# Two pairs of rank stages merged, and one more group stored by halves, in a low-rank conditioned layer

## The diff under test

The rank stages of rounds 3 and 4 run back to back, ahead of the finish stage of round 2, and those of rounds 5 and 6 ahead of the finish stage of round 4. Odd rounds now use the second half of the bank `pz`. Both rounds of a pair are announced to VectorE at the pair's end. Group 14 is stored as two units, instead of whole; group 15 was stored by units already.

```diff
+WHOLE = G - 2
...
-            for g in range(G - AHEAD, LAST):
+            for g in range(G - AHEAD, WHOLE):
                 store(g)
-            for u in range(2 * LAST, UNITS):
+            for u in range(2 * WHOLE, UNITS):
                 unit, lo, hi = unit_of(u)
                 at = unit % 2 * BANK
                 sp.wait_ge(added, u + 1)
-                sp.dma_start(out[LAST, :, at + lo:at + hi], x_unit(unit, lo, hi)).then_inc(part_stored, 16)
...
+                sp.dma_start(out[unit // C, :, at + lo:at + hi], x_unit(unit, lo, hi)).then_inc(part_stored, 16)
...
-                nc.vector.tensor_tensor(z[k % 2][:, 0:2 * PAIR], pz[:, 0:2 * PAIR],
+                nc.vector.tensor_tensor(z[k % 2][:, 0:2 * PAIR], pz[:, k % 2 * 2 * PAIR:(k % 2 + 1) * 2 * PAIR],
...
-            def ranks(k):
-                for g in (2 * k, 2 * k + 1):
+            def ranks(*rounds):
+                for g in range(2 * rounds[0], 2 * (rounds[-1] + 1)):
                     for piece in (("x0", "x1", "v") if g < EARLY else ("all",)):
                         pe.wait_ge(landed[g][piece], 16)
-                if k >= 1:
-                    pe.wait_ge(z_ready, k)
...
+                if rounds[0] >= 1:
+                    pe.wait_ge(z_ready, rounds[0])
+                for k in rounds:
+                    for layer in range(2):
+                        for c in range(C):
+                            for tile in range(TILES):
+                                g, pair = 2 * k + tile % 2, tile // 2 * 2 + layer
+                                at = c * BANK + pair * PAIR
+                                z_at = (k % 2 * 2 + layer) * PAIR
+                                last = nc.tensor.matmul(pz[PR * tile:PR * (tile + 1), z_at:z_at + PAIR],
+                                                        v_of(g, c, pair), x_of(g)[:, at:at + PAIR],
+                                                        start=c == 0, stop=c == C - 1)
+                last.then_inc(z_done, len(rounds))
...
             for k in range(2, K):
-                ranks(k)
+                if k in (3, 5):
+                    ranks(k, k + 1)
+                elif k in (2, K - 1):
+                    ranks(k)
                 finish(k - 1).then_inc(y_done, 4)
```

More of the change, by code:

```diff
@@ L165, in _ @@
                 sp.wait_ge(added, u + 1)
-                sp.dma_start(out[LAST, :, at + lo:at + hi], x_unit(unit, lo, hi)).then_inc(part_stored, 16)
-            sp.wait_ge(stored[0], 16 * (G // 2))
-            sp.wait_ge(stored[1], 16 * (G // 2 - 1))
-            sp.wait_ge(part_stored, 16 * (UNITS - 2 * LAST))
+                sp.dma_start(out[unit // C, :, at + lo:at + hi], x_unit(unit, lo, hi)).then_inc(part_stored, 16)
+            sp.wait_ge(stored[0], 16 * (WHOLE // 2))
+            sp.wait_ge(stored[1], 16 * (WHOLE // 2))
+            sp.wait_ge(part_stored, 16 * (UNITS - 2 * WHOLE))
         @block.gpsimd
```

## What the kernel has to compute

```python
# x (128, 64, 256); u = v = fside (128, 256, 16); b = cond (128, 256); W (256, 256); all float32
z1 = jnp.einsum('bfi,bir->bfr', x, v[:, 0]) / inch
z = jnp.einsum('bfr,bor->bfo', z1, u[:, 0]) / r
y = jnp.einsum('bfi,oi->bfo', x, W) + fc_bias + z + b
return x + jax.nn.gelu(y, approximate=False)
```

## Baseline

| what | value |
|---|---|
| median of 3 runs | 74.5 us (74.22 to 74.73) |
| the profiled execution's own time | 74.39 us |
| its span in the trace | 72.4 us |
| TensorE busy (matmuls) | 67.0 us, 92% of the span |
| ScalarE busy | 51.1 us, 71% |
| VectorE busy | 46.4 us, 64% |
| granted TensorE clock, mean | 0.999 |
| DMA moved | 21.47 MB, 297 GB/s over the span |

### Its profile

One profiled execution on the slowest core, in us unless ns is written; L12 is line 12 of the kernel. 1 busy time (PEld: TensorE's weight loads), 2 busy tenths in 40 slices (PEclk: granted clock), 3 DMA queues, 4 the chain that ended last, 5 costly groups with the idle time before them and its releaser, 6 DMA issues.

```text
span 72.4 us, 1760 instructions
## 1 busy us (share of the span) xinstructions
PE 67.0 (92%) x715; PEld 50.3 (70%) x715; DVE 46.4 (64%) x70; ACT 51.1 (71%) x88; POOL 8.9 (12%) x24
## 2 busy tenths in 40 slices
PE   3999899999999999999999999999999999999900
PEld 1316486778768887778687886888788868878800
DVE  3229771839995589375965399258937596574830
ACT  0758999056997899189937996589928992775520
POOL 3004100840004000400022000400040002200000
PEclk9999999999999999999999999999999999999999
DMA  0999999999999999999999899727060707037494
GB/s 0 227 392 371 377 368 397 421 404 424 413 399 421 409 425 418 413 435 402 336 360 309 347 343 370 286 79 276 34 256 0 285 14 290 0 161 290 186 383 140
DMA packets 7063, 21.47 MB, mean 297 GB/s; under 512 B 784, under 2 KB 2448, under 8 KB 7056
## 3 DMA queue, kind: packets, MB, share of 16 engines
q1 hardware_dynamic: 6768, 21.11, 76.1%
q10 hardware_dynamic: 288, 0.26, 1.0%
HBM read 12.98 MB, written 8.39 MB: 295 GB/s over the span
## 4 chain that ended last, share of the span: by engine, by line
PE 84%; DMA 6%; SPq 2%; ACT 2%; issue 1%; DVE 1%; ACTq 0%
PE py L340 60%; PE py L412 12%; PE pz L395 11%; DMA raw<-packed 6%; SPq L137 2%; ACT py L219 1%; ACT x_hi L206 1%; SPq L145 1%; DVE raw L294 1%; ACT py L226 1%; ACTq L218 0%
## 5 line engine op out<-in xcount | busy, mean ns | idle before, releaser
L294 DVE TENSOR_TENSOR raw<-py,raw 128x512 f32<-128x512 f32 (+1 forms) x33 | 20.8, 669 | 9.1 <-ACT py L226 9.0
L340 PE MATMUL py<-x_hi,w_hi 128*128 128x512 f32 (+1 forms) x64 | 26.2, 410 | 0.4 <-ACT py L219 0.4
L226 ACT ACTIVATE py<-py 128x512 f32<-128x512 f32 (+1 forms) x33 | 17.5, 559 | 10.5 <-PE py L412 8.8
L340 PE MATMUL py<-x_lo,w_hi 128*128 128x512 f32 (+1 forms) x64 | 24.8, 387 | 0.0
L340 PE MATMUL py<-x_hi,w_lo 128*128 128x512 f32 (+1 forms) x64 | 24.5, 383 | 0.0
L275 DVE TENSOR_TENSOR x_lo<-raw,x_hi 128x1024 fp32r<-128x1024 f32 x12 | 14.6, 1220 | 5.5 <-ACT x_hi L211 5.5
L219 ACT COPY py<-bias 128x512 f32<-128x512 f32 (+1 forms) x31 | 16.7, 571 | 1.8 <-DVE raw L294 1.8
L340 PEld LDWEIGHTS py<-x_hi,w_hi 128*128 128x128 f32 x64 | 12.0, 188 | 4.6 <-ACT py L219 1.0
L211 ACT CAST x_hi<-raw 128x1024 fp32r<-128x1024 f32 x12 | 12.5, 1043 | 2.5 <-DMA raw<-packed 2.5
L340 PEld LDWEIGHTS py<-x_hi,w_lo 128*128 128x128 f32 x64 | 12.0, 188 | 2.7 <-issue 0.2
L340 PEld LDWEIGHTS py<-x_lo,w_hi 128*128 128x128 f32 x64 | 12.0, 188 | 2.1
(11 more groups left out here) (18 smaller groups left out, 9.2 us busy)
## 6 DMA issues: line engine op xcount, KB each, us to landing
raw<-packed SPq DMA_DIRECT2D x12, 768.0 KB, 8.4
outT<-raw SPq DMA_DIRECT2D x15, 512.0 KB, 5.1
raw<-packed SPq DMA_DIRECT2D x8, 256.0 KB, 4.5
raw<-packed SPq DMA_DIRECT2D x8, 128.0 KB, 4.8
w_raw<-wT ACTq DMA_DIRECT2D x2, 128.0 KB, 3.9
outT<-raw SPq DMA_DIRECT2D x1, 256.0 KB, 2.4
outT<-raw SPq DMA_DIRECT2D x2, 128.0 KB, 2.4
cond_fc<-bias_in SPq DMA_DIRECT2D x1, 129.0 KB, 4.2
```

The lines of the kernel that those rows point to most:

```text
L226: nc.scalar.activation(y_of(u), y_of(u), ACT.Gelu).then_inc(gelu_done, 1)
L294: nc.vector.tensor_tensor(x, y_of(u), x, ALU.add).then_inc(added, 1)
L340: return nc.tensor.matmul(y_of(u), w[:, c, o * P:(o + 1) * P], x[g % XR][:, c * BANK + lo:c * BANK + hi], start=u < LATE_BIAS and (n, c) = ...
```

## Forecast, written ahead of the run

The prediction took TensorE to bound the kernel where the change acts, with the tail of stores after it. From 74.5 us it took 0.34 us for two merges and 0.15 us for the tail: 74.0 us, range 73.6 to 74.4 us.

## Timing with the edit

New time over old: 0.988, so faster.

| | before | after |
|---|---|---|
| median | 74.5 us (7 runs, 74.11 to 74.73) | 73.69 us (7 runs, 73.27 to 75.19) |
| ratio, with its 95% interval | | 0.988 (0.985 to 0.992) |
| the profiled execution's own time | 74.39 us | 75.19 us |
| its span | 72.4 us | 73.2 us |
| TensorE, start of the first rank stage to the end of the last matmul | 11.28 to 68.75 us: 57.47 us | 12.76 to 69.85 us: 57.09 us |

The ratio compares the fast runs alone, here without the 75.19 and 74.55 us of the changed kernel, so it is not the quotient of the medians. The profiled execution of the changed kernel is the one of 75.19 us: a piece of the first loads landed late, so that everything behind it starts 1.48 us later (12.76 instead of 11.28 us), and only lengths within it, not its end, are compared here.

A forecast was written before the change was run, and what follows sets the result against it.

The forecast's parts named there:

- only TensorE's own time counts before the tail: From 8.3 to 68.8 us the chain of waits is TensorE's work alone, at a granted clock of 0.999.
- each merge saves the step of 0.17 us: Between two rank stages run back to back, the step from one into the next goes: 0.17 us, 0.34 us for both.
- nothing new holds TensorE up: At the merged stages, group 9, wanted at 28.2 us, has 1.2 us left, and ScalarE's 1.46 us idle absorbs its later start.
- the delay of 0.84 us: Finish stages behind the merged rank stages end 0.84 us later, so ScalarE starts its round later.
- the earlier half of group 14 is worth 0.15 us in the tail: In the tail, group 14's first half leaves about 0.6 us earlier, into half-idle DMA engines: 0.15 us counted.
- smaller pieces moving more slowly: In the tail's stores, smaller pieces move somewhat slower; allowed for within the 0.15 us counted.
- The sum: Whole kernel: 74.5 - 0.34 - 0.15 = 74.0 us, range 73.6 to 74.4 us.
- faster by over 1%: Whole kernel's time: the outcome of a gain above 1%, chance 0.24.
- within 1%: Whole kernel's time: the outcome of a change of at most 1% either way, chance 0.71.

## Review

### Why the prediction was right, and which term was too small

The main cause of the shorter time is twofold, and each part was measured alone. Merging two pairs of rank stages takes two changes of stage out of TensorE's unbroken work: it shortens the stretch from its first rank stage to its last matmul from 57.47 to 57.09 us, and with the merging alone it was 57.07 us and the kernel took 74.04 us beside 74.39 us. Storing group 14 by units starts the stores at the end earlier: it shortens the tail behind the last matmul from 3.65 to 3.35 us, and with that alone the kernel took 74.12 us beside 74.39 us. Together the traces show 0.38 + 0.30 = 0.68 us; the ratio was 0.988 (0.985 to 0.992) in the first measurement, about 0.9 us, and 0.994 (0.991 to 0.997) in a second, about 0.4 us.

Point by point:

- **That only TensorE's own time counts before the tail: right.** The chain of waits after the change is TensorE alone between the early seeds and the tail. With four rank stages moved to where they add a change of stage each, and the same matmuls, the stretch grew by 0.70 us and the time by 0.8% (74.90 beside 74.39 us).
- **That each merge saves the step of 0.17 us: right in size, only in part where it was forecast.** It saved 0.18 to 0.20 us (0.38 us for two in the changed kernel, 0.40 us with the merging alone), and the added steps cost 0.175 us each. The prediction took the step from a stage's 1.01 us and the 0.81 us in which its matmuls start, which is 0.20 us rather than its 0.17 us, and forecast 1.01 + 0.84 = 1.85 us for a merged pair. The pair took 1.89 us, so 0.13 us of the gain is in the merged stage (2.02 us before). The rest appears as main products of 5.66 instead of 5.71 us ahead of rank stages, which the prediction did not count; why those are shorter stays open. By the Trainium skill (TensorEngine Tiling (Array Packing), Key Properties), changing the tiling mode, not merely the tile, drains TensorE. The trace agrees at the rank stages: the weight loads idle for 0.35 us into a rank stage and 0.20 us out of it, and no such gap is seen between two rank stages of a pair. From a finish stage into a main product, though, where the tile shape changes too, the weight loads show no idle time. That a drain is the reason is the Trainium skill's word; the runs show the gaps, and the price of one change of stage more or fewer.
- **That nothing new holds TensorE up: right, with less to spare than one trace tells.** The merged stage wants group 9 a round earlier. It was there 2.3 us before the stage in one trace of the changed kernel and 1.9 us in another (19.09 + 7.2 us, against 28.20); with the merging alone its load was issued at 19.48 us and took 8.5 us, which left only 0.6 us before the stage at 28.57 us. ScalarE's idle time between rounds shrank from 1.46 to 0.45 us, as the delay of 0.84 us and the saved step foretold. (The finish stages that end later are those of rounds 2 and 4; the prediction counted them by the pass in which TensorE runs them, 3 and 5.)
- **That the earlier half of group 14 is worth 0.15 us in the tail: the term that was too small, by half.** It left 0.6 us earlier, as forecast, and was worth 0.30 us in the traces: the tail is 3.35 us in all three with the group stored by units as its halves are ready, 3.60 to 3.68 us in the three with it stored whole. With the store changed alone, the ratio of 0.9968 (0.9947 to 0.9989) allows 0.1 to 0.4 us. The mechanism was right: with both halves held back until the whole group was done, the tail was 3.77 us and the time that of the kernel before (ratio 1.0001, 0.9966 to 1.0036). From the last matmul to the end of the last addition it is 0.85 us before (68.75 to 69.60) and after (68.35 to 69.20); all of the gain is in the last store, which lands 2.0 us after its issue instead of 2.3 us. The prediction took a part away for smaller pieces moving more slowly; the run with both halves held back leaves room for 0.1 us of that (3.77 against 3.65 us, one trace each), which the interval of its time is too wide to show.
- **The sum.** 74.5 - 0.49 = 74.0 us was forecast; the first median was 73.69 us, near the lower end of the stated range (73.6 us), and the second 73.94 us. By the lengths in the traces, which agree on 57.09 and 3.35 us in two executions, the sum should have been 74.5 - 0.68 = 73.8 us. The second ratio, though, is 0.44 us (0.2 to 0.7 us), close to the 0.49 us forecast. So that the sum fits the second measurement does not show that its tail term was right, and what stands between the traces' 0.68 us and the times stays open. The first ratio lies in the outcome given a chance of 0.24 (faster by over 1%), the second in the one given 0.71 (within 1%).

### What to carry to other kernels

Where one engine works without a gap, count the changes of kind in its instruction stream, not only its instructions: here one more or one fewer was worth about 0.18 us, and work moved so that like follows like came free as long as its data had landed and the engines behind had slack. Price a step as a stage's length less the time in which its own instructions start, and check that price with a kernel that adds several steps, since four of them stand clear of the noise where one does not. At the end of a kernel, look for the stretch in which the DMA engines idle just before the last stores: what can leave into it shortens the last store's landing, and splitting without leaving earlier did nothing here.

### What the runs showed of the hardware beyond that

- The traffic of a store started 0.8 us after its issue began. In the kernel before, group 14's store was issued at 67.72 us, and the stretches show no traffic from 67.9 to 68.5 us:

```profile
67.90:68.50 0.60, 0.60 (x8) 0.60 (x6) 0.54 (x1) 0.40 (x2) 0.00 (x0) 1.00 0.00 0
68.50:69.10 0.60, 0.24 (x3) 0.03 (x1) 0.48 (x2) 0.33 (x1) 0.00 (x0) 1.00 0.97 396
```

- A store of 256 KB with few others ahead of it landed in 2.0 to 2.1 us, one of 128 KB at the end of the same kernels in 2.0 to 2.3 us, so size hardly mattered there. The Trainium skill (DMA: Bandwidth & Descriptors, Anatomy of one DMA — SWDGE (gpsimd) path) puts a transfer issued from GpSimd at 2.0 us of fixed time plus the bytes at 436 GB/s; an estimate by the Trainium skill's figures would be 2.6 us for 256 KB. These stores, issued from SyncE, took less.
- The arrival of the first loads varies by itself: in the traces of six executions with the same load program, TensorE's first rank stage starts at 11.18 to 11.65 us, and in one at 12.76 us. That is more than the whole change is worth, so lengths between fixed points of TensorE's program were the sharper measure here.
